# Scores of two heads in one 128-column matmul instead of two 64-column ones

**Profile.** The page is one execution under the profiler, slowest core; times in us unless marked ns, Lnnn a source line. Parts: engine busy times, 40 slices in busy tenths (PEclk is TensorE's granted clock), DMA queues, the critical chain, the costliest instruction groups (busy, mean ns, idle before and its releaser), DMA issues. The chain is left out here.

```text
span 3495.2 us, 53651 instructions
## 1 busy us (share of the span) xinstructions
PE 3135.2 (90%) x17680; PEld 2432.3 (70%) x17680; DVE 1874.6 (54%) x3153; ACT 1449.0 (41%) x4444; POOL 1123.1 (32%) x1018
## 2 busy tenths in 40 slices
PE   5999958888857779999999999977999999999968
PEld 4888834444436647877878787755788888888856
DVE  6343456767736646555555555555544444444455
ACT  2222169898942224444444444311333333233323
POOL 1232324444420223343333334223422222222114
PEclk8999979999989889999999999988999999999987
DMA  4333331000001111111111111001111111111101
GB/s 145 101 90 102 99 103 28 18 27 26 14 7 69 43 37 40 52 40 52 40 38 47 37 52 40 16 9 39 40 52 39 51 39 51 39 51 43 41 17 49
DMA packets 171159, 167.97 MB, mean 48 GB/s; under 512 B 10864, under 2 KB 142576, under 8 KB 164512
## 3 DMA queue, kind: packets, MB, share of 16 engines
q1 hardware_dynamic: 171040, 166.33, 15.8%
HBM read 127.50 MB, written 38.80 MB: 48 GB/s over the span
## 5 line engine op out<-in xcount | busy, mean ns | idle before, releaser
L836 DVE TENSOR_TENSOR X<-X,at_ps_wo 128x512 f32<-128x512 f32 x128 | 88.1, 688 | 373.1 <-PE at_ps_wo L700 373.1
L598 POOL TENSOR_TENSOR at_prob<-at_prob,at_rc 128x1024 f32<-128x1024 f32 x32 | 61.0, 1906 | 604.0 <-DVE at_rc L865 604.0
L1340 DVE TENSOR_TENSOR at_q_tok<-at_ps_q,at_rr 128x512 f32<-128x512 f32 x128 | 88.2, 689 | 309.5 <-POOL at_rr L1100 309.5
L2510 ACT ACTIVATE lin_q<-lin_ps_a,lin_qmax 128x64 f32<-128x64 f32 x1024 | 248.4, 532 | 0.0
L1247 ACT ACTIVATE at_q_tok<-at_ps_q 128x128 f32<-128x128 f32 x512 | 135.1, 279 | 240.3 <-PE at_ps_q L1143 240.3
L342 PE MATMUL kv_bank<-kv_w_hi,kv_ct_hi 128*128 128x512 f32 x512 | 208.8, 408 | 21.8 <-DVE kv_w_lo L260 21.8
L700 PE MATMUL at_ps_wo<-at_wo_hi,at_ot_hi 128*128 128x512 f32 x512 | 213.7, 417 | 11.4 <-DVE at_ot_lo L824 11.4
L1196 PE MATMUL at_ps_wo<-at_wo_hi,at_ot_hi 128*128 128x512 f32 x512 | 212.6, 415 | 12.2 <-DVE at_ot_lo L1324 12.2
L1143 PE MATMUL at_ps_q<-at_wq_hi,at_xt_hi 128*128 128x512 f32 x512 | 216.4, 423 | 6.9 <-POOL at_wq_lo L1084 3.9
L644 PE MATMUL at_ps_q<-at_xt_hi,at_wq_hi 128*128 128x512 f32 x512 | 213.2, 416 | 5.7 <-DVE at_xt_lo L884 5.7
L773 ACT CAST at_ot_hi<-at_ps_pv 128x512 fp32r<-128x512 f32 x128 | 75.1, 587 | 330.0 <-PE at_ps_pv L687 329.9
(11 more groups left out here) (336 smaller groups left out, 8459.8 us busy)
## 6 DMA issues: line engine op xcount, KB each, us to landing
at_v_raw<-v_scratch SPq DMA_DIRECT2D x256, 128.0 KB, 3.0
v_scratch<-kv_vsb SPq DMA_DIRECT2D x32, 512.0 KB, 3.6
kT_scratch<-kv_kts SPq DMA_DIRECT2D x32, 512.0 KB, 4.1
at_wq_raw<-wq_dram SPq DMA_DIRECT2D x16, 1024.0 KB, 5.5
at_k<-kT_scratch SPq DMA_DIRECT2D x64, 256.0 KB, 2.8
at_wo_raw<-wo_dram SPq DMA_DIRECT2D x16, 1024.0 KB, 5.7
lin_ctx<-ctx_dram SPq DMA_DIRECT2D x32, 256.0 KB, 4.1
kv_kts<-wkv_dram SPq DMA_DIRECT2D x4, 1024.0 KB, 5.9
```

The source lines that it names most:

```text
L598: nc.gpsimd.tensor_tensor(half, half, over_keys(rc[:, :]), ALU.mult).then_inc(s["prob"], 1)
L836: nc.vector.tensor_tensor(tile, tile, wo_ps[:, :], ALU.add).then_inc(s["xacc"], 1)
L1340: nc.vector.tensor_tensor(q_tok[:, t % 2, :, :], q_ps[t % 2][:, :, :], rr[:, t % 2, :].unsqueeze(2).to_broadcast([P, GROUP, HD]), ALU.mult)\
L2510: ex = nc.scalar.activation(q[:, u, i, DH0 * h:DH0 * h + DH0], queries_ps(i)[:, DH0 * h:DH0 * h + DH0], ACT.Exp, bias=qmax[:, u, i, h:h + 1])
```

**Old kernel.**

- time, median of 3 runs: 3499.11 us (3496.94 to 3500.99)
- the profiled execution, its own time: 3496.94 us
- span of the profiled execution: 3495.2 us
- TensorE (PE) busy: 3135.2 us, 90%
- weight loads (PEld) busy: 2432.3 us, 70%
- VectorE busy: 1874.6 us, 54%
- ScalarE busy: 1449.0 us, 41%
- GpSimd busy: 1123.1 us, 32%
- granted TensorE clock, mean: 0.955 of full speed

**Task.**

```python
q = _rmsnorm((hidden_states @ Wq.T).reshape(bsz, q_len, 32, 128).transpose(0, 2, 1, 3), q_norm_w)
k = _rmsnorm(jnp.repeat(k, 4, axis=1), k_norm_w)
v = jnp.repeat(v, 4, axis=1)
scores = jnp.einsum('bhqd,bhkd->bhqk', q, k) * scale + attention_mask[:, :, :, :kv_len]
probs = jax.nn.softmax(scores, axis=-1)
out = jnp.einsum('bhqk,bhkd->bhqd', probs, v)
out = out.transpose(0, 2, 1, 3).reshape(bsz, q_len, 32 * 128) @ Wo.T
```

**Change tried.** The two matmuls per pair of heads (64 stationary columns each, to the lower and upper 64 output partitions) become one with 128 stationary columns and all 128 output partitions. The values written are the same, at the same places. The semaphore that tells of finished scores now counts one for each slot, not two, and its waits are renumbered.

```diff
@@ -1056,7 +1056,7 @@
                     if not (isinstance(g, int) and m == NS - 1):
-                        sp.wait_ge(s["sc"], at("sc", 2 * m))
+                        sp.wait_ge(s["sc"], at("sc", m))
                         load_k(g, j + 1)
@@ -1160,11 +1160,11 @@
                 for b in range(2):
                     for hp in range(2):
-                        for side in range(2):
-                            mm = nc.tensor.matmul(sc_ps[own(side), 4 * t + 2 * hp + b, :], q[:, t, b, 2 * hp + side, :],
-                                                  k[:, j % 2, P * t + S * b:P * t + S * b + S], start=True, stop=True)
-                            if t == TPS - 1 and b and hp:
-                                mm.then_inc(s["sc"], 1)
+                        columns = q[:, t, b, 2 * hp:2 * hp + 2, :].rearrange("p h q -> p (h q)")
+                        mm = nc.tensor.matmul(sc_ps[:, 4 * t + 2 * hp + b, :], columns,
+                                              k[:, j % 2, P * t + S * b:P * t + S * b + S], start=True, stop=True)
+                if t == TPS - 1:
+                    mm.then_inc(s["sc"], 1)
@@ -1342,7 +1342,7 @@
             def softmax_shift(m, j):
-                dve.wait_ge(s["sc"], at("sc", 2 * m + 2))
+                dve.wait_ge(s["sc"], at("sc", m + 1))
```

**Outcome.** Run time went up by 0.54%.

| | before | after |
|---|---|---|
| time, median of 5 runs | 3496.95 us (3496.20 to 3500.99) | 3516.32 us (3515.48 to 3519.45) |
| ratio to before | | 1.0054 (95%: 1.0039 to 1.0068) |
| span of the profiled execution | 3495.2 us | 3511.7 us |
| PE busy, records | 3135.2 us, 17680 | 3156.7 us, 16656 |
| PEld busy | 2432.3 us | 2483.3 us |

The change made the kernel slower by 0.54%, 19 us. 1024 matmul records are gone, and yet TensorE is busy for longer. The stage of the change grew by 17.8 us in the two profiled executions, whose spans differ by 16.5. The median of the kernel before stands here over two executions more than the 3499.11 us that the forecast started from.

What follows compares the result with a forecast made beforehand. TensorE was taken to bound the rms attention. Scores went from 109 us (96 x 0.82 + 32 x 0.94) to 114 us (128 x 0.89) plus 0 to 4; less rounding, +5 us: 3504 us, between 3497 and 3511.

Steps and rivals of the forecast that it cites:

- the direction: Whole kernel: slower, with +5 us expected; chances were slower 0.32, within 0.2% 0.58, faster 0.10.
- the price of a record: Rms attention scores after the change: each 128-column record costs about 0.11 us whatever its stream, eight cost 0.89 us.
- the first tile of each slot: Rms attention scores, t = 0: 0.94 us before; after, 0.89 us, plus 0.12 if it keeps its extra (0 to 4 us altogether).
- TensorE bounds the stage: Rms attention: TensorE busy 397.13 of 400 us, so one tile's scores cost the kernel what they cost TensorE.
- a tile's scores cost 0.82 us before: Rms attention before the change: 0.82 us of TensorE time per tile, taken for 96 tiles.
- The strongest case for the other side: Merged score loads overlap in a longer run: 0.09 us a record, 0.72 a tile, 17 us saved, 3482 us; faster had 0.10.
- rounding: Sum over the rms attention scores: rounding of the profile rows takes off some 2 us, leaving +5 us expected.
- the sum of +5 to +9: All 128 tiles' scores: 109 us before, 114 us after plus 0 to 4 us for t = 0.
- a change within 0.2%: Whole kernel: time stays within 0.2% of before; chance 0.58.

**Why the prediction was wrong: the direction and the price of a record held, the first tile of each slot did not.**

The main cause of the slowdown of 19 us (ratio 1.0054, 1.0039 to 1.0068) is the price of weight loads. Merging two 64-column f32 matmuls halves the records of a tile from 16 to 8 (an f32 matmul shows as two records in the profile), but each of the 8 costs a load of 128 columns, about 0.11 us. Around one tile's scores that is 1.24 us against 1.155 before, or some 12 of the 16.1 us that were measured around all scores; the other 4 come from the first tile of each slot (t = 0; a slot is four tiles whose scores VectorE reads at once), which truly waits for VectorE. With half of the moving columns left out the merged kernel took just as long (1.0055 of before, and 1.24 us for the same stretch around a tile's scores), so the stream of up to 64 columns costs nothing here. The 16 narrow records had cost 0.61 us together, 0.038 each, because neighbours went to different halves of the array and ran side by side: with the four matmuls of one half put ahead of the four of the other, and nothing else changed, they cost 0.89 us and the kernel took 3532.22 us (1.0093 of before).

The Trainium skill's page "TensorE: Matmul & The Clock Gate" (LDWEIGHTS) prices a load by its columns, at P / 1.2 ns, which is an estimated 107 ns for 128 columns and 53 for 64. The trace agrees: merged records cost about 0.11 us each, and narrow ones on the same half 0.89 / 16 = 0.055 us. The Trainium skill's page "TensorEngine Tiling (Array Packing)" (Key Properties) has it that different tiles can load and multiply in parallel, and that a change of the tiling mode drains TensorE. The trace agrees with the first (0.61 us against 0.89). It fits the second: the narrow scores start 0.32 us after the last output matmul and the merged ones 0.23, its stream; that the 0.09 us are such a drain was not tested.

Point by point:

- That TensorE bounds the stage, so that its price is the kernel's: right. It was 397.13 of 400 us busy before and 397.56 after, at a granted clock of 1.00, and the stage grew by 17.8 us, 16.1 of them around the scores.
- That a tile's scores cost 0.82 us before: right, over 91 tiles (the stretch from the last output matmul to the second pv matmul is 1.155 us, less 0.34 for one output and one pv matmul in it).
- That a merged record costs 0.11 us and eight of them 0.89, taken from four such records in the other attention: right (1.24 less 0.34 is 0.90). These tiles alone cost 7.7 us. The strongest case for the other side, that a longer run of them costs 0.09 each and a tile 0.72, did not come.
- That the tile with t = 0 goes from 0.94 to between 0.89 and 1.01 us: wrong, and this is the step that failed. It went to 1.15 (a stretch of 1.49 us). The forecast took its late start for a fixed extra of at most 0.12 us on a tile that "waits for more", and did not look which of its waits is unmet, nor what ends it. It is VectorE, whose subtraction reads the scores' PSUM until 1714.20 in the kernel before, when the first load starts at 1714.31, and until 1509.80 in the changed one, when it starts at 1509.92. So the scores can start only 0.03 us sooner behind the output matmul than before, where they gain 0.09 elsewhere, and with its load fetched late the run of eight takes 0.88 us, not 0.81. 30 such tiles cost 6.4 us where -2 to +2 had been forecast. With the row maximum taken over 8 keys, which frees VectorE about 0.9 us earlier, the stretch fell to 1.24 us in all of them and the changed stage lost 8.1 us. Merged and separate matmuls, both with that short maximum, stood 12.2 us apart around the scores and 10.0 by the medians, though 16.2 over the whole stage of one profiled execution each.
- That rounding takes some 2 us off the sum of +5 to +9: wrong. The t > 0 tiles alone measured 7.7 us, where 96 tiles at 0.07 had made 6.7, and nothing in the rows pointed down.
- Not in the sum: the first seven tiles, most of them in stretches where the granted clock is below 1.00. They cost 2.0 us around the scores.

Together: 7.7 + 6.4 + 2.0 around the scores and 1.7 net elsewhere in the stage make 17.8 us; the medians differ by 19.4. Which steps carry the 1.7 us was not tested, nor why the medians differ by 1.6 us more than the stage. The direction was forecast for the right reason, but with most of the chance (0.58) on a change within 0.2%. A difference of +5 us was forecast on a median of 3499.11; two executions more brought that median to 3496.95, so the time of 3504 us missed by 12 us and the difference by 14.

**What to carry to other kernels.**

Price a small f32 matmul by its stationary columns, not by how many matmuls there are: two half-width matmuls that alternate between the halves of the array cost less than one of full width. That is shown here for 64 moving columns; where the moving side is longer than the load it was not tried. When such a stretch has an outlier with a late start, find the end of the work that it waits for (here VectorE's last read of the PSUM) before it is put in the sum, since on a tile that truly waits the early fetch of the first load is lost (here +0.21 us against +0.085 where nothing is waited for).

**What the runs showed of the hardware that was not expected.**

The order alone of the same 16 narrow records is worth 0.28 us a tile with t > 0 and 0.93% of the kernel (1.0076 to 1.0110). And halving the moving side of the merged records, from 64 to 32 columns, moved nothing (1.24 us a section before and after).
